# One table set for Exp and Ln, two-input forms of VectorE's small casts, and first statistics on VectorE, in a Mamba block with a routed feed-forward

## The chip, the cores and the metric

The kernel runs on one core of a Trainium2 chip. The metric is the time on the device in microseconds (us), from the start of the program to its end, as the median of several executions. Lower is better. The core has five engines that each run their own queue in order and meet at semaphores: TensorE (PE: matrix products and transposes), VectorE (DVE), ScalarE (ACT: functions from loaded tables), GpSimd (POOL) and SyncE (SP: most of the DMA transfers).

## The reference

The input is 8 sequences of 1024 tokens with 512 channels, all in float32. The kernel computes two residual layers. The first is a selective scan (Mamba) layer, the second a routed feed-forward layer with 8 experts, of which each token uses 2.

```python
xz = einsum('bld,ed->ble', layernorm(x), in_proj_w); x_ssm, z = split(xz)
x_conv = silu(causal_conv4(x_ssm) + conv_b)            # 4 taps per channel
Bm, Cm, d = split(x_conv @ x_proj_w.T)                 # 16, 16 and 1 columns
delta = softplus(d); A = -exp(A_log)                   # 512 channels x 16 states
h = exp(delta * A) * h + delta * Bm * x_conv           # over the 1024 tokens
y = sum_n(h * Cm); y = (y + D * x_conv) * silu(z)
x = x + y @ out_proj_w.T
t = layernorm(x); p = softmax(t @ router_w.T + router_b)
w, i = top_k(p, 2); w = w / (sum(w) + 1e-10)
x = x + sum_k w[k] * (t @ expert_weights[i[k]])
```

## The kernel before

**Tiles.** The 8192 tokens are 16 blocks of 512, two per sequence. A block's activations lie with 128 channels on the partitions and 512 tokens along them, in C = 4 chunks, or with 128 tokens on the partitions, in Q = 4 tiles. `half` is 0 or 1 for the first or second block of a sequence.

**The loop.** `ITERATIONS` is -1 to 18. Iteration `j` runs the scan of block `j`, and between its pieces the preparation of block `p = j + 1` (normalisation, projection, convolution, delta) and the rest of block `r = j - 1` (output projection, residual, second normalisation, router), and the experts of an older group of blocks. The scan is 16 states by 4 chunks, 64 places of a list. All the other work is put between these places by hand, in the tables `POST`, `PREP`, `EXPERTS` and `COMBINE`, where each step has a place such as 43.88. All engines walk the same list, and each issues in this order what belongs to it. So an instruction that waits holds everything behind it on its engine. There is no planner at run time.

**The scan.** For each state, SyncE loads the row of B scaled by delta into `b_ring`, spread over the partitions. GpSimd multiplies it with `xc` into `u`, two chunks at once (L786). ScalarE computes the decay, Exp of `dt` times a per-lane factor, into a PSUM bank (L930). VectorE runs the recurrence `h` (L1094) from the bank and from `u`. TensorE transposes `h` (L1265), and VectorE sums it into `acc` with the C column (L1102), with ScalarE taking the first state (L939). GpSimd may write `u` only when the scan that used its place has run.

**Steps that the change touches.**

- `norm_stat` (ScalarE, L944 to L957) makes mean and sum of squares of a tile: a Copy with accumulation (L952), the scaled mean (L954), a Square with accumulation (L956). GpSimd makes `rstd` by a power and `shift` (`norm_rstd`, L767 to L776), ScalarE applies them (`norm_apply`, L972), TensorE transposes and ScalarE evicts into `xnT` (L979), the input of the projection. For the first block this stands in iteration -1, where no scan runs.
- `silu_x` (L1002 to L1007) applies Silu to the four chunks of `xc`. For even iterations it waits for `edge_added`, VectorE's addition of the convolution over the block's edge (L1122). `silu_z` (L1008 to L1011) does the gate.
- `dt_exp` (L1016 to L1023) makes softplus: Abs (L1019), Exp (L1021), Ln of that plus 1 (L1023). `dt_plus` on VectorE (L1127) adds the maximum with 0, and `b_scale` (L1133) scales the rows of B.
- ScalarE's table loads are automatic: one is put ahead of an activation whose function isn't in the table set at hand. The set with Exp that is chosen does not have Ln.
- `gate_top` (VectorE, L1159 to L1169) casts the two expert indices of each token from integers to `top_lane` (L1162), subtracts the top logit (`below_top`, L1163), and compares with the lane numbers (`pick`, L1167). `gate_sum` is L1173, `row_of` L1174 to L1192 (with `picked_row`, L1187, and a cast into `row_at`, L1192).
- `new_group` (L1193 to L1230) makes the tables of a group of blocks, once for each of 9 groups: a chain of small operations from `tiles_i` (L1204) to `tile_row` (L1224), each waiting for the one before.
- `gate_weights` on GpSimd (L822 to L857) makes the two weights of each token with three powers (L846, L850, L855) and small products (L851 among them).
- `const_step` counts GpSimd's constants at the start; GpSimd, VectorE and TensorE wait for 14 of them.

All other steps are the same in both kernels. The functions that the change touches follow, with the profile's line numbers.

Of the kernel before, what the change touches and what calls it, by code (L numbers as in the profile page):

```python
# [5 lines left out]
def mamba_moe_kernel(nc, x, in_w, conv_w, conv_b, xp_w, a_log, d_param, out_w,  # L6
# [3 lines left out]
    i32 = mybir.dt.int32  # L10
# [4 lines left out]
    P = 128  # L15
# [346 lines left out]
    with ctx:  # L362
        def sb(name, shape, dt=fp32):
            return ctx.enter_context(nc.sbuf_tensor(name, shape, dt))
# [23 lines left out]
        total = sb("total", [P, Q])  # L388
        spread = sb("spread", [P, Q])
# [34 lines left out]
        top_lane = sb("top_lane", [P, Q, TOP])  # L424
# [22 lines left out]
        tiles_i = sb("tiles_i", [P, E], i32)  # L447
        tiles_f = sb("tiles_f", [P, E])
# [3 lines left out]
        row_f = sb("row_f", [P, 1])  # L452
        tile_row = [sb(f"tile_row{i}", [P, 1], i32) for i in range(2)]
# [34 lines left out]
        total_ready = sem("total_ready")  # L488
        stat_ready = sem("stat_ready")
# [57 lines left out]
        GATE_STEPS, WEIGHT_STEPS, TABLE_STEPS = 2 * Q + 2, 15, 14  # L547
# [191 lines left out]
        def _(pool):  # L739
# [5 lines left out]
            nc.gpsimd.memset(minus_one[:], -1.0).then_inc(const_step, 1)  # L745
            nc.gpsimd.memset(mask_before[0][:, 0, :], 0.0).then_inc(const_step, 1)
# [8 lines left out]
            pool.wait_ge(const_step, 11)  # L755
# [6 lines left out]
            pool.wait_ge(const_step, 14)  # L762
# [141 lines left out]
        def _(act):  # L904
# [6 lines left out]
            nc.scalar.dma_start(b_router[:], router_b.rearrange("(a n) -> a n", a=1).to_broadcast([P, E])).then_inc(weights_loaded, 16)  # L911
            act.wait_ge(zeros_ready, 1)
# [3 lines left out]
            def steps_of(j, half, pair, steps):  # L916
                p, r = j + 1, j - 1
                for s in steps:
# [25 lines left out]
                    elif s[0] == "norm_stat":  # L944
                        q = s[1]
                        if p == 0:
                            act.wait_ge(first_loaded[q], 16)
                        else:
                            act.wait_ge(x_loaded[q % 2], 16 * (2 * (p - 1) + q // 2 + 1))
# [3 lines left out]
                        act.wait_ge(total_ready, p * Q + q + 1)  # L953
# [48 lines left out]
                    elif s[0] == "silu_x":  # L1002
                        for c in range(C):
# [3 lines left out]
                            nc.scalar.activation(xc[:, 1 - half, c, :], xc[:, 1 - half, c, :], ACT.Silu, bias=b_conv[:, c:c + 1]).then_inc(xc_ready, 1)  # L1007
                    elif s[0] == "silu_z":  # L1008
                        of = j + s[2]
                        wait_used(act, j, ("z_project", C - 1, s[2]))  # L1010
                        nc.scalar.activation(sz[:, of % 2], sz[:, of % 2], ACT.Silu).then_inc(sz_ready, 1)  # L1011
# [406 lines left out]
```

## Time and profile before

| | before |
|---|---|
| median of 3 runs | 2710.67 us |
| lowest and highest | 2710.31 and 2716.07 us |
| the profiled execution | 2706.66 us, of which 2704.8 us span |
| granted clock of TensorE, mean | 0.946 |

The profile is of one execution, and its span is from the first to the last instruction. The page gives busy time by engine, the chain of waits, the costliest groups of instructions and the DMA queues. Answers on stretches and lines come from the same trace. A busy share is a mean over the whole kernel. "idle before" is the time in which an engine did nothing just before an instruction, with what ended it. L12 is line 12 of the kernel.

### The profile page before, as it was taken

The page shows a single profiled execution, that of the slowest core. Times are in us where ns is not written, and L with a number is a line of the kernel's source. Part 1 is how long each engine was busy: PE and PEld are TensorE (multiplying, and loading weights), DVE is VectorE, ACT ScalarE, POOL GpSimd, SP SyncE. Part 2 cuts the span into 40 slices and gives each one's busy share as a digit, 9 for nine tenths or more (in the row PEclk, how much of TensorE's full clock was granted, in tenths as well). Part 3 has the DMA queues.
Part 4 walks back from the last instruction along what each step waited for, and adds up shares of the span by engine and source line. Part 5 has one row for each costly group of instructions (what it writes and reads, how often), then busy time and mean ns, then how long its engine had stood idle before and what let it go on. Part 6 is the DMA issues. An engine that isn't in the chain of part 4 may idle for free.

```text
span 2704.8 us, 34829 instructions
## 1 busy us (share of the span) xinstructions
PE 2265.1 (84%) x9510; PEld 1308.8 (48%) x9510; DVE 2192.0 (81%) x2888; ACT 1689.7 (62%) x3057; POOL 1792.0 (66%) x1354
## 2 busy tenths in 40 slices
PE   5667777798988888798988889798988889798986
PEld 2435443455545454455545455454545455455432
DVE  1798989899898989899898989989898989878200
ACT  4656575667676686667676676667676676555321
POOL 0556676657576776768686776768686776758351
PEclk9778788899999999999998999999999999999998
DMA  2773421324234454435444444435344353447785
GB/s 92 274 278 110 138 93 43 103 74 133 83 121 116 123 151 111 141 102 160 110 144 123 115 153 110 144 102 168 110 134 136 106 155 106 138 140 195 209 230 144
DMA packets 192572, 366.29 MB, mean 135 GB/s; under 512 B 22912, under 2 KB 22912, under 8 KB 192384
## 3 DMA queue, kind: packets, MB, share of 16 engines
q1 hardware_dynamic: 144272, 263.26, 30.3%
q0 software_dynamic: 28672, 67.13, 11.5%
q10 hardware_dynamic: 19440, 33.69, 3.4%
q8 instruction: 83, 1.36, 0.2%
q14 instruction: 105, 0.86, 0.1%
HBM read 212.73 MB, written 151.26 MB: 135 GB/s over the span
## 4 chain that ended last, share of the span: by engine, by line
PE 32%; DVE 17%; POOL 14%; issue 11%; ACT 5%; DMA 2%; SPq 0%; DVEq 0%; POOLq 0%; ACTq 0%
PE bank L1250 12%; PE bank L1254 11%; PE bank L1265 7%; DVE h L1094 7%; POOL u L786 7%; DVE acc L1102 6%; ACT bank L930 2%; POOL sz L810 2%; DVE xc L1115 2%; PE bank L1245 1%; ACT L930 1%; POOL x_out L884 1%; DVE top_lane L1162 1%; DMA xe<-row_scratch 1%; ACT L1023 1%
## 5 line engine op out<-in xcount | busy, mean ns | idle before, releaser
L786 POOL TENSOR_TENSOR u<-xc,b_ring 128x1024 f32<-128x1024 f32 x512 | 1232.9, 2428 | 605.7 <-DVE h L1094 477.0
L930 ACT ACTIVATE bank<-dt,neg_a 128x512 f32<-128x512 f32 x1024 | 698.0, 687 | 489.3 <-DVE h L1094 434.9
L1265 PE MATMUL bank<-ident,h 128*128 128x128 f32 x4096 | 631.4, 288 | 224.2 <-DVE h L1094 114.4
L1265 PEld LDWEIGHTS bank<-ident,h 128*128 128x128 f32 x4096 | 503.1, 148 | 541.3 <-issue 202.5
L1094 DVE TENSOR_TENSOR_SCAN h<-bank,h_last,u 128x512 f32<-128x512 f32 x512 | 653.4, 1278 | 105.7 <-ACT bank L930 75.2
L1094 DVE TENSOR_TENSOR_SCAN h<-bank,u 128x512 f32<-128x512 f32 x512 | 623.2, 1220 | 110.0 <-ACT bank L930 71.8
L1102 DVE SCALAR_TENSOR_TENSOR acc<-bank,ct,acc 128x512 f32<-128x512 f32 x960 | 699.1, 729 | 6.0 <-PE bank L1265 5.5
L1250 PE MATMUL bank<-w_exp,xeT 128*128 x764 | 375.3, 614 | 51.6 <-ACT xeT L1063 19.2
L1254 PE MATMUL bank<-w_exp,xeT 128*128 x764 | 361.0, 595 | 0.0
L1250 PE MATMUL bank<-xnT,w_in 128*128 128x512 f32 x512 | 257.0, 626 | 21.7 <-DVE acc L1102 19.0
L1254 PE MATMUL bank<-xnT,w_in 128*128 128x512 f32 x512 | 243.3, 598 | 0.0
L1254 PEld LDWEIGHTS bank<-w_exp,xeT 128*128 128x128 f32 x764 | 141.3, 192 | 153.7 <-issue 153.7
L1250 PEld LDWEIGHTS bank<-w_exp,xeT 128*128 128x128 f32 x764 | 133.1, 193 | 169.3 <-issue 168.9
L1115 DVE SCALAR_TENSOR_TENSOR xc<-bank,w_conv,xc 128x511 f32<-128x511 f32 (+2 forms) x192 | 141.1, 741 | 32.2 <-ACT edge L993 31.9
L1070 ACT ACTIVATE ye<-bank 128x512 f32<-128x512 f32 x165 | 96.4, 584 | 101.8 <-PE bank L1254 91.4
L884 POOL DMA_INDIRECT x_out<-result_scratch,rows_of x88 | 143.4, 1630 | 24.8 <-DMA x_out<-result_scratch,rows_of 11.0
L1063 ACT ACTIVATE xeT<-bank 128x512 f32<-128x512 f32 x191 | 110.7, 587 | 77.7 <-PE bank L1265 58.8
L1250 PEld LDWEIGHTS bank<-xnT,w_in 128*128 128x128 f32 x512 | 91.5, 199 | 106.9 <-issue 73.5
L1254 PEld LDWEIGHTS bank<-xnT,w_in 128*128 128x128 f32 x512 | 91.4, 193 | 81.9 <-issue 81.9
L1250 PE MATMUL bank<-w_out,sz 128*128 128x512 f32 x256 | 123.4, 605 | 3.1 <-POOL sz L810 3.1
L1265 PE MATMUL bank<-ident,xe 128*128 128x128 f32 x660 | 104.3, 282 | 24.4 <-DMA xe<-row_scratch 23.7
L1254 PE MATMUL bank<-w_out,sz 128*128 128x512 f32 x256 | 120.4, 592 | 0.0
(156 smaller groups left out, 2305.7 us busy)
## 6 DMA issues: line engine op xcount, KB each, us to landing
b_ring<-b_scratch SPq DMA_DIRECT2D x256, 256.0 KB, 3.7
xe<-row_scratch SPq DMA_DIRECT2D x165, 256.0 KB, 3.0
result_scratch<-ye SPq DMA_DIRECT2D x165, 256.0 KB, 2.8
row_scratch<-x_out ACTq DMA_DIRECT2D x32, 1024.0 KB, 5.6
x<-in_x SPq DMA_DIRECT2D x66, 256.0 KB, 4.6
x_scratch<-x SPq DMA_DIRECT2D x64, 256.0 KB, 2.1
xn<-in_x SPq DMA_DIRECT2D x62, 256.0 KB, 3.2
x_out<-x_scratch SPq DMA_DIRECT2D x44, 256.0 KB, 3.7
```

Source lines behind the costliest of these rows:

```text
L786: nc.gpsimd.tensor_tensor(out=u[:, at:at + 2, :], in0=xc[:, half, 2 * k:2 * k + 2, :], in1=b_ring[:, n % ROWS:n % ROWS + 1, :].to_broadcas ...
L810: nc.gpsimd.tensor_tensor(out=sz[:, 1 - half, c, :], in0=xc[:, 1 - half, c, :], in1=sz[:, 1 - half, c, :], op=ALU.mult).then_inc(y_gated, 1)
L884: nc.gpsimd.indirect_dma_start(x_out[:, q % 2, :], None, res_dram[g % 3][:, :], bass.IndirectOffsetOnAxis(ap=rows_of[g % 3][:, pos * Q + q ...
L930: nc.scalar.activation(decay_bank(j, n, c)[:], dt[:, half, :], ACT.Exp, scale=neg_a[:, c, n:n + 1]).then_inc(decay_ready, 1)
L1063: nc.scalar.activation(xeT[:, tile % 2], ps[:].rearrange("p (k t) -> p k t", k=C), ACT.Copy).then_inc(free, 1)
L1070: nc.scalar.activation(ye_of(tile), ps[:], ACT.Copy).then_inc(free, 1)
L1094: nc.vector.tensor_tensor_scan(out=h[:, n % 2, c, :], data0=decay_bank(j, n, c)[:], data1=u[:, g % UR, :], initial=first, op0=ALU.mult, op ...
L1102: nc.vector.scalar_tensor_tensor(out=acc[:, q, :], in0=hT_bank(k)[:], scalar=ct[:, ip, q, m:m + 1], in1=acc[:, q, :], op0=ALU.mult, op1=AL ...
L1115: nc.vector.scalar_tensor_tensor(out=xc[:, 1 - half, c, away:T], in0=ps[:, 0:T - away], scalar=w_conv[:, c, EDGE - away:TAPS - away], in1= ...
L1250: nc.tensor.matmul(ps, left(k), right(k), start=(k == 0), stop=False)
L1254: last = nc.tensor.matmul(ps, left(k), right(k), start=False, stop=(k == C - 1))
L1265: last = nc.tensor.transpose(ps[:, k * P:(k + 1) * P], tile(k), ident[:])
```

## The change

It does four things.

1. ScalarE's table loads are written by hand. The set `natural_log_exp_and_others`, which holds Exp and Ln, is loaded at the start and after each `silu_x` and `silu_z`; `silu_and_others` is loaded ahead of them, and there ahead of their waits too. A load written by hand takes the place of the automatic ones in the whole kernel.
2. Of VectorE's small operations with one tensor input, `top_lane` is dropped, and `pick` compares with the integer indices in `top_at`. `row_at`, `tiles_i`, `tiles_f`, `past`, `tile_expert` and `tile_row` get forms with a second tensor input (zeros, ones or a constant made at the start). The last two are left out of the diff below; they follow the pattern of `past`, with `ones` and `row_limit` as second input.
3. For the first block, `norm_stat` runs on VectorE with bn_stats and bn_aggr, and two small operations bring mean and sum of squares into the old form.
4. GpSimd makes three more constants at the start, the waits for `const_step` go from 14 to 17, and `gate_top` counts one step less.

```diff
--- before.py
+++ after.py
@@ buffers and constants @@
+        first_stat = sb("first_stat", [P, Q, 6])
+        first_mv = sb("first_mv", [P, Q, 2])
...
-        top_lane = sb("top_lane", [P, Q, TOP])
...
+        whole_tiles = sb("whole_tiles", [P, E], i32)
...
+        row_limit = sb("row_limit", [P, 2])
...
-        GATE_STEPS, WEIGHT_STEPS, TABLE_STEPS = 2 * Q + 2, 15, 14
+        GATE_STEPS, WEIGHT_STEPS, TABLE_STEPS = 2 * Q + 1, 15, 14
@@ GpSimd @@
+            for k in range(2):
+                nc.gpsimd.memset(row_limit[:, k:k + 1], float((k + 1) * REGION - P)).then_inc(const_step, 1)
+            nc.gpsimd.memset(whole_tiles[:], -P).then_inc(const_step, 1)
...
@@ ScalarE @@
+            nc.scalar.preload_act_table_set("natural_log_exp_and_others")
             act.wait_ge(zeros_ready, 1)
...
                     elif s[0] == "norm_stat":
                         q = s[1]
                         if p == 0:
-                            act.wait_ge(first_loaded[q], 16)
-                        else:
-                            act.wait_ge(x_loaded[q % 2], 16 * (2 * (p - 1) + q // 2 + 1))
+                            squared[0] += 1
+                            continue
+                        act.wait_ge(x_loaded[q % 2], 16 * (2 * (p - 1) + q // 2 + 1))
...
                     elif s[0] == "silu_x":
+                        nc.scalar.preload_act_table_set("silu_and_others")
                         for c in range(C):
...
+                        nc.scalar.preload_act_table_set("natural_log_exp_and_others")
                     elif s[0] == "silu_z":
                         of = j + s[2]
+                        nc.scalar.preload_act_table_set("silu_and_others")
                         wait_used(act, j, ("z_project", C - 1, s[2]))
                         nc.scalar.activation(sz[:, of % 2], sz[:, of % 2], ACT.Silu).then_inc(sz_ready, 1)
+                        nc.scalar.preload_act_table_set("natural_log_exp_and_others")
@@ VectorE @@
+                    elif s[0] == "norm_stat" and p == 0:
+                        q = s[1]
+                        dve.wait_ge(first_loaded[q], 16)
+                        nc.vector.bn_stats(out=first_stat[:, q, :], in_=xn_of(p, q)).then_inc(first_half, 1)
+                        dve.wait_ge(first_half, q + 1)
+                        nc.vector.bn_aggr(out=first_mv[:, q, :], in_=first_stat[:, q, :]).then_inc(first_mv_ready, 1)
+                        dve.wait_ge(first_mv_ready, q + 1)
+                        nc.vector.tensor_scalar(mean[:, q:q + 1], first_mv[:, q, 0:1], -1.0, None, ALU.mult).then_inc(mean_ready, 1)
+                        nc.vector.tensor_scalar(spread[:, q:q + 1], first_mv[:, q, 1:2], float(D), None, ALU.mult).then_inc(stat_ready, 1)
...
                     elif s[0] == "gate_top":
...
-                        nc.vector.tensor_copy(top_lane[:], top_at[:, :, 0:TOP]).then_inc(gate_step, 1)
                         nc.vector.tensor_tensor(out=below_top[:], in0=top_logit[:], in1=top_logit[:, :, 0:1].to_broadcast([P, Q, 8]),
                                                 op=ALU.subtract).then_inc(below_ready, 1)
-                        dve.wait_ge(gate_step, r * GATE_STEPS + 2 * Q + 1)
                         first = GROUP_OF[r][1] * Q
...
-                                                in1=top_lane[:].rearrange("p q (k a) -> p q k a", a=1).to_broadcast([P, Q, TOP, E]),
+                                                in1=top_at[:, :, 0:TOP].rearrange("p q (k a) -> p q k a", a=1).to_broadcast([P, Q, TOP, E]),
...
-                        nc.vector.tensor_copy(row_at[:, tiles, :], row_f32[:, tiles, :]).then_inc(rows_ready, 1)
+                        nc.vector.tensor_tensor(out=row_at[:, tiles, :], in0=row_f32[:, tiles, :],
+                                                in1=mask_before[0][:, 0, :].rearrange("p (q k) -> p q k", q=Q), op=ALU.add).then_inc(rows_ready, 1)
...
-                        link(nc.vector.tensor_scalar(tiles_i[:], fill[:], -P, None, ALU.bitwise_and))
-                        link(nc.vector.tensor_copy(tiles_f[:], tiles_i[:]))
+                        link(nc.vector.tensor_tensor(out=tiles_i[:], in0=fill[:], in1=whole_tiles[:], op=ALU.bitwise_and))
+                        link(nc.vector.tensor_tensor(out=tiles_f[:], in0=tiles_i[:], in1=mask_before[0][:, 0, :], op=ALU.add))
...
-                        link(nc.vector.tensor_scalar(past[:, 0, :], tiles_to[:], tile_at[:, 0:1], None, ALU.is_le))
+                        link(nc.vector.scalar_tensor_tensor(out=past[:, 0, :], in0=tiles_to[:], scalar=tile_at[:, 0:1], in1=ones[:, 0:E],
+                                                            op0=ALU.is_le, op1=ALU.mult))
...
```

## Rows read from the trace of the kernel before

**Rows 1.** The page, part 1: busy us, share of the span, instructions.
```profile
PE 2265.1 (84%) x9510; PEld 1308.8 (48%) x9510; DVE 2192.0 (81%) x2888; ACT 1689.7 (62%) x3057; POOL 1792.0 (66%) x1354
```

**Rows 2.** Chain of waits, 1340 to 1385 us: start us, us, what.
```profile
1342.48 1.82 DVE top_lane L1162
...
1372.66 1.28 ACT L1023
```

**Rows 3.** Groups by line: engine, operation, names, shapes | busy us, mean ns | idle before.
```profile
L930 ACT ACT_TABLE_LOAD x47 | 60.3, 1283 | 0.8
...
L1149 DVE TENSOR_TENSOR x<-bank,x 128x512 f32<-128x512 f32 x64 | 44.1, 689 | 42.7 <-PE bank L1254 42.6
...
L1162 DVE CAST top_lane<-top_at 128x8 f32<-128x8 uint32 x16 | 29.1, 1816 | 0.0
...
L1023 ACT ACT_TABLE_LOAD x16 | 20.5, 1283 | 0.3
...
L1204 DVE TENSOR_SCALAR tiles_i<-fill 128x8 int32<-128x8 int32 x9 | 11.1, 1229 | 0.0
...
L1076 DVE MEMSET x_out<- 128x512 f32 x1 | 0.5, 485 | 0.9 <-PEq L1408 0.9
```

**Rows 4.** Busy time by stretch: us, PE, PEld, DVE, ACT, POOL, clock, DMA.
```profile
1340.00:1362.00 22.00, 17.69 (x77) 9.91 (x76) 21.73 (x35) 12.18 (x22) 13.28 (x23) 1.00 0.22 73
```

**Rows 5.** Timeline, 1373 to 1377 us: start us, us, engine, line, operation, names.
```profile
1373.95 0.63 ACT L1023 ACTIVATE sp<-sp 128x512 f32<-128x512 f32 x1
...
1374.68 0.69 DVE L1127 SCALAR_TENSOR_TENSOR dt<-bank,sp 128x512 f32<-128x512 f32 x1 [1.32 <-issue]
...
1376.62 1.22 DVE L1094 TENSOR_TENSOR_SCAN h<-bank,u 128x512 f32<-128x512 f32 x1 [0.48 <-ACT bank L930]
```

**Rows 6.** Waits of VectorE: whole span, then 1340 to 1385: us, times, longest.
```profile
DVE dt L1127 <- issue: 16.4, 13, 1.5
...
DVE h L1094 <- ACT bank L930: 1.8, 2, 1.3
```

**Rows 7.** Timeline of GpSimd, 1226 to 1235 us.
```profile
1226.95 2.35 POOL L786 TENSOR_TENSOR u<-xc,b_ring 128x1024 f32<-128x1024 f32 x1 [0.54 <-DVE h L1094]
...
1234.49 2.36 POOL L786 TENSOR_TENSOR u<-xc,b_ring 128x1024 f32<-128x1024 f32 x1 [1.04 <-DVE h L1094]
```

**Rows 8.** Timeline of ScalarE at two loads ahead of Silu.
```profile
438.69 1.28 ACT L1007 ACT_TABLE_LOAD   x1 [4.72 <-DVE xc L1122]
...
1357.92 1.28 ACT L1007 ACT_TABLE_LOAD   x1 [0.55 <-DVE xc L1122]
```

**Rows 9.** Timeline of GpSimd and VectorE, 1341 to 1343 us.
```profile
1341.92 2.35 POOL L786 TENSOR_TENSOR u<-xc,b_ring 128x1024 f32<-128x1024 f32 x1 [3.63 <-DVE h L1094]
...
1342.40 1.90 DVE L1162 CAST top_lane<-top_at 128x8 f32<-128x8 uint32 x1
```

**Rows 10.** Timeline of GpSimd and VectorE, 1356 to 1358 us.
```profile
1356.99 1.04 POOL L846 TENSOR_TENSOR recip<-prob_sum,minus_one 128x4 f32<-128x4 f32 x1 [0.85 <-DVE prob_sum L1173]
...
1357.67 0.17 DVE L1122 TENSOR_TENSOR xc<-xc,edge_sum 128x12 f32<-128x12 f32 x1
```

**Rows 11.** One line: count, shortest/median/longest ns, first and last start us.
```profile
L1187 DVE TENSOR_TENSOR picked_row<-pick,rank_row x32: 183/190/194, 296.9 to 2594.0; 128x32 f32<-128x32 f32 x32
...
L851 POOL TENSOR_TENSOR top_prob<-top_prob,recip x16: 202/210/236, 297.4 to 2583.1; 128x8 f32<-128x8 f32 x16
```

**Rows 12.** Timeline of ScalarE and VectorE, start to 57 us.
```profile
4.71 1.28 ACT L952 ACT_TABLE_LOAD   x1 [4.71 <-DMA xn<-in_x]
...
11.18 1.52 ACT L972 ACTIVATE xn<-xn,shift,rstd 128x512 f32<-128x512 f32 x2 [1.48 <-POOL shift L776]
...
19.08 1.52 ACT L972 ACTIVATE x<-x,shift,rstd 128x512 f32<-128x512 f32 x2 [1.36 <-POOL shift L776]
...
21.95 0.60 ACT L979 ACTIVATE xnT<-bank 128x512 f32<-128x512 f32 x1 [0.26 <-PE bank L1265]
...
56.78 0.69 DVE L1127 SCALAR_TENSOR_TENSOR dt<-bank,sp 128x512 f32<-128x512 f32 x1 [14.23 <-ACT sp L1023]
```

More of the change, by code:

```diff
@@ L488, in mamba_moe_kernel @@
         total_ready = sem("total_ready")
+        first_half = sem("first_half")
+        first_mv_ready = sem("first_mv_ready")
         stat_ready = sem("stat_ready")
@@ L754, in _ @@
                            allow_small_or_imprecise_dtypes=True).then_inc(const_step, 1)
-            pool.wait_ge(const_step, 11)
+            pool.wait_ge(const_step, 14)
             nc.gpsimd.affine_select(out=ident[:], in_=ident[:], compare_op=ALU.not_equal, fill=1.0, base=0,
@@ L761, in _ @@
                                     pattern=[[0, P]], channel_multiplier=1).then_inc(const_step, 1)
-            pool.wait_ge(const_step, 14)
+            pool.wait_ge(const_step, 17)
             def steps_of(j, half, pair, steps):
@@ L952, in steps_of @@
                         nc.scalar.activation(square[:], xn_of(p, q), ACT.Copy, accum_out=total[:, q:q + 1]).then_inc(total_ready, 1)
-                        act.wait_ge(total_ready, p * Q + q + 1)
+                        act.wait_ge(total_ready, (p - 1) * Q + q + 1)
                         nc.scalar.activation(mean[:, q:q + 1], total[:, q:q + 1], ACT.Copy, scale=-1.0 / D).then_inc(mean_ready, 1)
@@ L1076, in _ @@
             nc.vector.memset(x_out[:, 0, :], 0.0).then_inc(zeros_ready, 1)
-            dve.wait_ge(const_step, 14)
+            dve.wait_ge(const_step, 17)
             def steps_of(j, half, pair, steps):
@@ L1220, in steps_of @@
                         link(nc.vector.tensor_reduce(passed[:], past[:], AX.X, ALU.add))
-                        link(nc.vector.tensor_scalar(tile_expert[g % 2][:], passed[:, 0:1], float(E - 1), None, ALU.min))
+                        link(nc.vector.scalar_tensor_tensor(out=tile_expert[g % 2][:], in0=passed[:, 0:1], scalar=float(E - 1), in1=ones[:, 0:1],
+                                                            op0=ALU.min, op1=ALU.mult))
                         link(nc.vector.scalar_tensor_tensor(out=row_f[:], in0=passed[:, 0:1], scalar=float(CAP), in1=passed[:, 1:2],
                                                             op0=ALU.mult, op1=ALU.subtract))
-                        nc.vector.tensor_scalar(tile_row[g % 2][:], row_f[:], tile_at[:, g % 2:g % 2 + 1], float((g % 2 + 1) * REGION - P),
-                                                ALU.add, ALU.min).then_inc(table_step, 1)
+                        nc.vector.scalar_tensor_tensor(out=tile_row[g % 2][:], in0=row_f[:], scalar=tile_at[:, g % 2:g % 2 + 1],
+                                                       in1=row_limit[:, g % 2:g % 2 + 1], op0=ALU.add, op1=ALU.min).then_inc(table_step, 1)
                         dve.wait_ge(table_step, base + TABLE_STEPS)
@@ L1235, in _ @@
         def _(pe):
-            pe.wait_ge(const_step, 14)
+            pe.wait_ge(const_step, 17)
             def take(j, key):
```

## The prediction

> **What bounds the kernel now.** I read five views in this order. The page's busy shares come first: PE 84% and DVE 81% of the span, so neither is alone the bound [rows 1]. A share is a mean over stages, so the chain of waits comes next. I read it over one block, 1340 to 1385 us. It shows which instruction ended last at each step, and two things in it are no arithmetic. One is a cast of 8 numbers per lane, `top_lane` at L1162, which holds the chain for 1.82 us. The other is a table load of ScalarE ahead of the logarithm at L1023, 1.28 us [rows 2]. Then the grouped lines give how often each occurs and what it costs [rows 3]. The timeline gives what lies beside it. Last, busy time by stretch: VectorE is busy 21.73 of the 22.00 us from 1340 to 1362, around the cast [rows 4], so there its own queue is the bound. What is taken off that queue, or off what it waits for, moves the rest of the block forward. Elsewhere in the block TensorE or GpSimd is late, but each starts on rows that VectorE releases. So I treat a gain as kept unless a neighbour has no room, and look for that neighbour each time.
>
> **Exp and Ln in one table set.** Before, each block loads Ln's table at L1023 (16 loads of 1283 ns) and Exp's again at the next decay, among the 47 loads of L930 [rows 3]. The edit takes both away, 2 x 16 = 32 loads, and leaves those around the two Silu steps. Work on the path, in one block [rows 5]: VectorE has been idle 1.32 us when `dt` (L1127) starts at 1374.68, since it waits for Ln. Ln comes 1.28 us earlier, so L1127 does too. The scan behind it has waited another 0.48 us for the decay that stood behind the second load; that decay is then ready in time. The gain is the wait taken (at most 1.28) plus 0.48, about 1.74 us. The waits of L1127 are 13 and sum to 16.4 us [rows 6]; a few exceed 1.28 (the largest is 1.5), so 16.2 of them goes. With 13 x 0.48 for the decay that is 22.4. Block 0 stands with the start, below, and for the two blocks left I take a decay gap of 0.35 each: 0.7. Sum 23.1. Who is late next: the two scans behind L1127 need `u` of GpSimd. At the like place of the block before, at 1226.95, GpSimd had waited only 0.54 us for the scan before it, so it can follow only 0.54 at once. But it waits 1.04 us at the next such place [rows 7], so I take it that it catches up. Bounds of the term: 13 x 0.54 = 7 if it does not, 23.1 if it does; I take 23.1, as the scan at 1376.62 waits for the decay there, not for `u` [rows 5].
>
> By the Trainium skill, ScalarE: Activation LUTs, What ACT_TABLE_LOAD costs, a switch takes about 1.28 us plus 1.38 us of drain. The rows show the next activation, at 1373.95, 1.29 us behind the start of its load at 1372.66 [rows 2, 5], so they do not show that drain beyond some 0.1 us; by the page's 2.66 us the two loads would be worth 5.3 us to ScalarE, of which VectorE could take at most its own idle time, the same 1.32 + 0.48. The sum goes by the rows.
>
> **Silu's loads by hand.** They stand ahead of the wait now. Where ScalarE waited for `edge_added` before it loaded, the load falls into that wait: at 438.69 it had been idle 4.72 us, and in block 0 about as long; the six others are like 1357.92, 0.55 [rows 8]. Two loads hidden, 2.6 us. The 0.55 in the six I cost at nothing: the chain there runs through GpSimd's gate weights and `u`, not through ScalarE. The loads of Exp after each Silu stay where they were in effect, as the decay comes next anyway.
>
> **The casts.** `top_lane` costs 1.90 us for 8 numbers per lane. It starts 0.48 us after GpSimd's `u` and ends 30 ns after `u` does [rows 9]: it is held until `u` ends. The timeline has it so in 15 blocks of 16. `tiles_i` (L1204) is held likewise in 7 of its 9 places: the nine take 11.1 us, where 9 x 0.17 would be 1.5, so 9.6 of it is holding [rows 3]. The change drops `top_lane`; in its place `below_top` (L1163) comes first, then `pick`, and for `tiles_i` it puts a two-input operation. All of these read two tensors from SBUF. Are they held by `u` too? No row shows it, since `below_top` stands behind the cast and so behind `u`. Bounds: 0 us if they are, 15 x 1.82 + 9.6 = 36.9 us if they are not. The nearest rows are VectorE's two-input operations inside GpSimd's powers, which also read two inputs from SBUF. The addition of `edge_sum` (L1122) at 1357.67 starts 0.68 us into a power of 1.04 and takes its usual 0.17; so do the 7 of that kind and the 15 of L1187 that start inside a power, as none of the 32 of L1187 takes over 194 ns [rows 10, 11]. What holds a cast to the end does not hold these. That they do touch shows in L851: under L1187 it takes up to 236 ns where the least of 16 is 202 [rows 11], 34 ns for an overlap of 0.16. So they take turns, and I take not held. Against it: a power of four numbers computes more than it reads, while `u` reads 1024 numbers a lane all the way. For taking turns I subtract 34 ns for each two-input operation that will stand beside a `u`, 15 x 2 and about 5 in each of 7 groups, 2.2 us: 34.7. Is it kept? TensorE has the time to follow: it is busy 17.69 of the 22.00 us around the cast [rows 4], 4.3 idle for the 1.82. The other conversions (L1192, L1205, L1217 to L1224) stand behind these, and I take 0.2 us in either form: nought.
>
> What the Trainium skill says on it, SBUF — State Buffer, Who interferes with whom: a VectorE instruction with two SBUF inputs contends with a GpSimd instruction that reads SBUF, and the section's rule is an exclusive lock, for the whole instruction. It speaks against this part of the change: by it the casts would bring 0 us, and the total would be that of the first rival. The hold of `top_lane` agrees with it; the 22 operations inside powers do not.
>
> **First block's statistics.** Before, ScalarE waits for x until 4.71, loads a table for 1.28, and runs the four tiles between other work; the last eviction into `xnT` ends at 22.55 [rows 12]. After, VectorE, which does nothing until 30 us, takes them. No row shows bn_stats; nearest is the 128x512 addition of L1149 at 0.69 us, bounds are the memset of that size at 0.49 (L1076) and the scan at 1.22 [rows 3, 5]. With three small operations 0.2 us apart a tile costs 0.69 + 0.6 + 0.04 = 1.33 us. Tiles 0 and 1 are done at 4.71 + 2.66 = 7.4. ScalarE waited 1.48 us for GpSimd's chain ahead of the first L972, so that one starts at 8.9. From the second L972 to the end of its last eviction it is 22.55 - 19.08 = 3.5 us; the same for the first pair gives 12.4. Tiles 2 and 3 are done at 10.0, plus 1.5 = 11.5, so ScalarE is the limit, and another 3.5 us give 15.9. Gain 6.6 us (5.5 to 7.0 over the bounds). The projection also needs w_in, whose load was issued ahead of the first block's work; I take it to be there. Further on in the first block, the loads ahead of the first Exp (L1021) and of Ln are both on the way to `dt` at 56.78, for which VectorE waits 14.23 [rows 12]: 2.6 us. Start together 9.2. Three more memsets on GpSimd, smaller than the 0.49 us one, end before x is there: nought.
>
> **Sum.** 9.2 + 2.6 + 23.1 + 34.7 = 69.6 us off the profiled execution's 2706.66 (span 2704.8 and 1.9 around it) is 2637.1. The median shown, 2710.67, lies 4.0 above that execution, so the forecast is 2641.1, said as 2641.
>
> **Rivals.** First, `u` holds two-input operations as it holds the casts. Then `below_top` and the first operation of `new_group` take over the hold in full, the 34.7 us are lost, and the time is 2676. For it: only `u` reads without pause, and no row shows the pair. Against: the 22 operations in the powers. Second, GpSimd takes over the wait at `dt`: 13 x (1.74 - 0.54) = 15.6 us are lost, 2657. For it: its 0.54 us, and a VectorE that is ahead by another 2 us a block. Against: the scans near `dt` wait for the decay, not for `u` [rows 5]. Third, slower: the loads by hand come on top of the automatic ones instead of in their place. Each block then has two loads more around `silu_x`, where VectorE already waits 1.3 us for the decay behind them [rows 6], and keeps those at `dt`: 16 x 2.57 = 41 us on, and the dt and Silu terms are not had. With the casts' gain at nought, which this case needs, and the start's 6.6 off, it is 2745. It decides as soon as the 16 loads of L1023 are still counted [rows 3]; against it is that an automatic load stands only where the set changes. Fourth, small losses that eat most of it (a later TensorE behind `out_project`), 2700 to 2716.
>
> **How the numbers follow.** Forecast 0.50, first rival 0.27, second 0.12, slower rival 0.04, small losses 0.07. Within 0.2%, or 5.4 us, is about what a measurement of this kernel can tell from no change. The first three are faster, 0.89, with 0.03 of the small losses 0.92; same 0.03; slower 0.04 and 0.01 of the small losses, 0.05. The range runs from a start and dt gain that are 15 us better than worked out (each neighbour that I costed at nought gives a little) to 8 above the first rival: 2626 to 2684. It is wide because the casts have two ends and little between; the forecast's own range is 2628 to 2655.
>
> **What would show it.** Table loads: 32 fewer in all, none directly ahead of the Ln of L1023 or of the decay behind it; L1127's waits under 0.1 us. `xnT` complete near 16 us. `below_top` near 0.2 us in every block if the forecast holds, near 1.9 in 15 of them if the first rival does; likewise the first operation of `new_group`, 0.2 or up to 2.1. Waits of the scan for `u` behind `dt` over 0.5 us would show the second rival. The forecast is wrong if the gained time comes back as a longer wait for TensorE behind `out_project`, which I took to move with VectorE.

## The result, and the profile after

The changed kernel takes 2678.25 us (median of 4 runs, 2675.22 to 2681.76) against 2710.49 before. The ratio is 0.9879, with a 95% interval of 0.9857 to 0.9900. That is 32 us off, where 69.6 were forecast. It is within 3 us of the first rival (2676), in which `u` holds two-input operations as it holds casts. That rival had the mechanism of the casts right. That its total fits so well is in part luck: it kept the 23.1 us for dt, of which some 10 were not had, and put the start 3 us too low. The profiled execution took 2680.73 us, its span is 2678.6.

The page's busy shares of the changed kernel, part 1, answer to [rows 1]:

```profile
PE 2273.4 (85%) x9510; PEld 1317.7 (49%) x9510; DVE 2188.1 (82%) x2888; ACT 1639.6 (61%) x3005; POOL 1792.0 (67%) x1357
```

ScalarE is busy 50 us less. VectorE is busy only 4 us less, though 37 us of holding were to go and only the first statistics, some 4 us, came on. The groups by line of the changed kernel (columns as in [rows 3]) say why:

```profile
L1184 DVE TENSOR_TENSOR below_top<-top_logit 128x32 f32<-128x32 f32 x16 | 29.0, 1814 | 0.0
L1012 ACT ACT_TABLE_LOAD x16 | 20.5, 1283 | 0.3
L1018 ACT ACT_TABLE_LOAD x16 | 20.5, 1283 | 0.3
L1021 ACT ACT_TABLE_LOAD x16 | 20.5, 1283 | 0.3
L1024 ACT ACT_TABLE_LOAD x16 | 20.5, 1283 | 0.3
...
L1225 DVE TENSOR_TENSOR tiles_i<-fill,whole_tiles 128x8 int32<-128x8 int32 x9 | 6.8, 752 | 0.0
...
L920 ACT ACT_TABLE_LOAD x1 | 1.3, 1283 | 4.5 <-issue 4.5
```

There are 65 table loads, 32 fewer, none at Ln or at the decay. But `below_top` (L1184) now takes the 1.81 us on average that `top_lane` took. The timeline of the changed kernel at 1320 us shows the same picture as [rows 9]:

```profile
1320.45 2.36 POOL L794 TENSOR_TENSOR u<-xc,b_ring 128x1024 f32<-128x1024 f32 x1 [3.63 <-DVE h L1107]
...
1320.93 1.93 DVE L1184 TENSOR_TENSOR below_top<-top_logit 128x32 f32<-128x32 f32 x1
1322.78 0.21 DVE L1187 TENSOR_TENSOR pick<-lane,top_at 128x64 f32<-128x64 f32 x1
```

`u` ends at 1322.81, `below_top` at 1322.86. The two-input operation is held as the cast was. `pick` starts only when `u` ends, and takes 0.21 us.

At dt the waits of L1127 [rows 6] are gone: the changed kernel starts `dt` with no idle time in all blocks but the first. What stands behind it is in the timeline of the changed kernel, TensorE, ScalarE and VectorE, 1351 to 1359 us, and answers to [rows 5]:

```profile
1351.79 0.69 DVE L1149 SCALAR_TENSOR_TENSOR dt<-bank,sp 128x512 f32<-128x512 f32 x1
...
1354.95 1.88 PE L1277 MATMUL bank<-w_exp,xeT 128*128 x4
...
1356.93 0.60 ACT L1076 ACTIVATE xeT<-bank 128x512 f32<-128x512 f32 x1 [1.22 <-PE bank L1277]
1357.42 1.30 ACT L939 ACTIVATE bank<-dt,neg_a 128x512 f32<-128x512 f32 x2
...
1358.14 1.22 DVE L1107 TENSOR_TENSOR_SCAN h<-bank,u 128x512 f32<-128x512 f32 x1 [1.14 <-ACT bank L939]
```

The third scan behind `dt` waits 1.14 us for its decay. The decay stands on ScalarE's queue behind the eviction of expert rows into `xeT`, which waits 1.22 us for the product of TensorE that started at 1354.95. The timeline of before, TensorE and ScalarE, at the same place of the same block:

```profile
1376.69 1.88 PE L1254 MATMUL bank<-w_exp,xeT 128*128 x4
...
1378.61 1.06 ACT L1063 ACTIVATE xeT<-bank 128x512 f32<-128x512 f32 x2
...
1380.53 1.98 PE L1250 MATMUL bank<-xnT,w_in 128*128 128x512 f32 x4 [1.32 <-DVE acc L1102]
```

There the product started 0.07 us behind the first scan after `dt` (1376.62, [rows 5]), both evictions went in one go, and TensorE was then idle 1.32 us. In the changed kernel the product starts 1.77 us behind that scan (1353.18): the scans went ahead and TensorE did not. It had no time left: it is busy all 5.00 us around this place, as busy time by stretch shows (changed kernel, columns as in [rows 4]):

```profile
1352.00:1357.00 5.00, 5.00 (x24) 2.99 (x24) 4.79 (x6) 1.65 (x5) 4.53 (x4) 1.00 0.54 111
```

So part of what `dt` gave is paid back at the third scan. The waits over the whole span count it (waiter, releaser: us, times, longest), first before, then after:

```profile
ACT xeT L1063 <- PE bank L1254: 18.3, 4, 5.1
```

```profile
ACT xeT L1076 <- PE bank L1277: 32.7, 16, 6.7
```

There are twelve new waits, one behind each `dt` from the fifth on, of 1.0 to 1.3 us: 15.0 us of ScalarE's time together.

The start, ScalarE and VectorE of the changed kernel, answers to [rows 12]:

```profile
3.83 0.69 DVE L1120 BATCH_NORM_STATS2 first_stat<-xn 128x6 f32<-128x512 f32 x1 [2.42 <-DMA xn<-in_x]
...
7.60 1.52 ACT L981 ACTIVATE xn<-xn,shift,rstd 128x512 f32<-128x512 f32 x2 [1.84 <-POOL shift L784]
...
13.88 0.60 ACT L988 ACTIVATE xnT<-bank 128x512 f32<-128x512 f32 x1 [0.26 <-PE bank L1288]
...
44.61 0.69 DVE L1149 SCALAR_TENSOR_TENSOR dt<-bank,sp 128x512 f32<-128x512 f32 x1 [11.12 <-ACT sp L1036]
```

`xnT` is whole at 14.48 us (22.55 before, 15.9 forecast), and the first `dt` starts at 44.61 instead of 56.78: 12.2 us where 9.2 were forecast.

### The profile page after: what moved, and what is told of

Its sections match the earlier page's. It is cut to its first block, busy times and chain, and to the rows that moved or that the text cites. A ratio compares the mean times of both kernels' runs of the same rounds, so it can differ in the third digit from the quotient of the medians.

```text
span 2678.6 us, 34778 instructions
## 1 busy us (share of the span) xinstructions
PE 2273.4 (85%) x9510; PEld 1317.7 (49%) x9510; DVE 2188.1 (82%) x2888; ACT 1639.6 (61%) x3005; POOL 1792.0 (67%) x1357
## 4 chain that ended last, share of the span: by engine, by line
PE 34%; POOL 18%; DVE 15%; issue 13%; ACT 3%; DMA 2%; SPq 0%; DVEq 0%; POOLq 0%; ACTq 0%
PE bank L1273 12%; PE bank L1277 12%; POOL u L794 10%; PE bank L1288 8%; DVE h L1107 6%; DVE acc L1115 6%; DVE xc L1137 2%; PE bank L1268 2%; POOL sz L818 1%; POOL x_out L892 1%; ACT bank L939 1%; POOL row_scratch L879 1%; DMA xe<-row_scratch 1%; POOL row_scratch L877 1%; PE bank L1350 1%
## 5 line engine op out<-in xcount | busy, mean ns | idle before, releaser
L1288 PE MATMUL bank<-ident,h 128*128 128x128 f32 x4096 | 638.0, 289 | 225.5 <-DVE h L1107 110.5
L1137 DVE SCALAR_TENSOR_TENSOR xc<-bank,w_conv,xc 128x511 f32<-128x511 f32 (+2 forms) x192 | 140.6, 738 | 16.3 <-ACT edge L1002 15.9
```

The costliest lines, as they stand in the source:

```text
L1137: nc.vector.scalar_tensor_tensor(out=xc[:, 1 - half, c, away:T], in0=ps[:, 0:T - away], scalar=w_conv[:, c, EDGE - away:TAPS - away], in1= ...
L1288: last = nc.tensor.transpose(ps[:, k * P:(k + 1) * P], tile(k), ident[:])
```

## Experiments: one part at a time

**Tables alone.** The kernel before, with ScalarE's loads by hand as in the change and nothing else.

```diff
+            nc.scalar.preload_act_table_set("natural_log_exp_and_others")
             act.wait_ge(zeros_ready, 1)
...
                     elif s[0] == "silu_x":
+                        nc.scalar.preload_act_table_set("silu_and_others")
...
+                        nc.scalar.preload_act_table_set("natural_log_exp_and_others")
```

> The kernel before with the table loads by hand alone. Theory A (the terms as the prediction worked them): 23.1 at dt, 2.6 at Silu and 2.6 on the first block's way to dt, 28 us off, ratio 0.9896. Theory B (VectorE's gain at dt is partly given back to what is late next: GpSimd's u, or a decay that stands behind an eviction that waits for TensorE): 1.0 to 1.3 us a block instead of 1.74, 16 to 21 us off, ratio 0.992 to 0.994. In the changed kernel the dt of blocks 3 to 15 came earlier by about 1.3 us more from block to block, with everything in it, which speaks for B.

Measured: 0.9929 of before (0.9915 to 0.9943), 19.3 us off. The theory of a gain partly given back fits. To see where it goes I lined up the 64 scans between one `dt` and the next in the traces of before and of this kernel, in the 12 blocks from the fourth to the last but one, and took the mean of what each scan had gained. The first scan behind `dt` has gained 0.54 us (the decay). The third has lost 0.90 again. The others add up to 0.2, and the next `dt` gains 1.23. So the wait and the decay gave what was worked out (1.77 for 1.74), and half of that was paid back at the third scan: 1.08 us a block is left. The three steps are nearly the same behind each `dt` from the fifth on. The rest is not: at the 27th or the 34th scan a single block moves by up to 1.7 us, either way, in every kernel, so the mean over the blocks is a rough one. The first `dt` of this kernel starts at 52.43 instead of 56.78, 4.35 earlier. But 2.0 of that is lost again before the second. The gain from Silu's hidden loads shows in the rows: in the block of the load at 438.69 the 60th scan behind `dt` has gained 1.28 us, and in the six that are like 1357.92 it has gained 0.52. In five of those six the 61st and 63rd scan lose nearly all of it again. What of it stays in the time can't be told apart.

**Casts alone.** The kernel before, with `top_lane` dropped and the two-input forms.

```diff
-                        nc.vector.tensor_copy(top_lane[:], top_at[:, :, 0:TOP]).then_inc(gate_step, 1)
...
-                        link(nc.vector.tensor_scalar(tiles_i[:], fill[:], -P, None, ALU.bitwise_and))
+                        link(nc.vector.tensor_tensor(out=tiles_i[:], in0=fill[:], in1=whole_tiles[:], op=ALU.bitwise_and))
```

> The kernel before with the two-input forms alone. If a two-input operation is held by u as a cast is (below_top took 1.81 us in the changed kernel, as top_lane did before), only the shorter tiles_i and noise are left: 0 to 5 us off, ratio 0.998 to 1.000. If it is held only because of something else that the change moved, some 35 us off, 0.987.

Measured: 0.9999 (0.9987 to 1.0011). The line of `below_top` in this kernel (count, shortest/median/longest ns):

```profile
L1170 DVE TENSOR_TENSOR below_top<-top_logit x16: 193/1923/1927, 281.5 to 2576.9; 128x32 f32<-128x32 f32 x16
```

It is short only in the last block, where no `u` runs. The whole part is worth nothing that shows here. The hold has moved from one operation to the next.

**First block's statistics alone.** The kernel before, with `norm_stat` of the first block on VectorE.

```diff
                         if p == 0:
-                            act.wait_ge(first_loaded[q], 16)
-                        else:
...
+                            squared[0] += 1
+                            continue
```

> The kernel before with the first block's statistics on VectorE alone (ScalarE's tables automatic). Prediction: the input of the first projection is whole 6.6 us earlier and all of it is kept, 2704. Rival: part of it is lost to another wait of the start (the weights of the projection, or the zeroing of rows), 3 us or less. In the changed kernel the first dt came 12.2 us earlier, of which 2.6 to 3.9 are table loads, so 8 to 9 may be the size here.

Measured: 0.9964 (0.9951 to 0.9977), 9.8 us off. The forecast of 6.6 was small. In its trace the first `dt` starts at 48.79, 8.0 us earlier, so the start explains 8 of it.

The three parts alone make 19.3 + 0.3 + 9.8 = 29 us, the whole change 32. With intervals of 3 to 6 us either way that is the same.

**Ln's loads put back.** The changed kernel with a load ahead of Ln and one behind it.

```diff
+                        nc.scalar.preload_act_table_set("natural_log_exp_and_others")
                         nc.scalar.activation(sp[:], sp[:], ACT.Ln, bias=1.0).then_inc(sp_step, 1)
+                        nc.scalar.preload_act_table_set("natural_log_exp_and_others")
```

> The changed kernel with a table load by hand ahead of Ln and another behind it, so that the two loads that the change took away are back. Prediction's term: 23.1 of dt and 1.3 to 2.6 of the first block come back, 2703. By what the kernel with the tables alone gave (19 us in all, 4 of them ahead of the first dt), 15 to 19 us: 2694 to 2697.

Measured: 0.9922 (0.9908 to 0.9936), 2692.04 us, where the changed kernel has 0.9879. So 0.0043 or 12 us come back, with both intervals together 5 to 19. That is less than the prediction's term in any case, and within the noise of what the tables alone gave. The scans lined up against the changed kernel show the same three steps with the signs turned: -0.5 at the first scan, +0.9 at the third, -1.3 at the next `dt`, and the twelve waits of `xeT` are gone. So the dt term of the prediction, 23.1 us, comes out at some 12 to 15: 12 here, first block included, and 19.3 - 4.35 = 15 with the tables alone.

## Experiments: what holds the small operation

**The same step at another place.** The changed kernel with `gate_top` one scan later in the list.

```diff
-        "gate_top": [31.83],
+        "gate_top": [32.9],
```

> The changed kernel with the step gate_top one scan later in the list (place 32.9 for 31.83), where u has just ended. Theory 1 (the hold is a matter of what GpSimd does at that moment, and VectorE's queue bounds that stretch): below_top takes about 0.2 us instead of 1.81 in nearly every block, and 15 x 1.6 = 24 us go, to about 2652. Theory 2 (VectorE's time there is not the bound): below_top is short but the time stays within 5 us of 2678. Theory 3 (the small operation is slow by itself): below_top stays at 1.8 us.

Measured: 0.9803 (0.9788 to 0.9819), 2659.18 us, 19 us less than the changed kernel. The line of `below_top` in this kernel:

```profile
L1184 DVE TENSOR_TENSOR below_top<-top_logit x16: 179/182/193, 272.7 to 2522.2; 128x32 f32<-128x32 f32 x16
```

It takes 0.18 us in all 16 blocks. GpSimd starts a `u` behind every second scan; behind the other ones it is just ending it. The operation isn't slow, its place was. Of 15 x 1.74 = 26 us taken off VectorE's queue about 19 are kept.

**Probes.** The changed kernel with one more small operation ahead of `below_top`, in a form by block, and a copy inside GpSimd's power.

```diff
+                        if r % 4 == 0:
+                            nc.vector.tensor_reduce(probe[:, :, 0], top_logit[:], AX.X, ALU.add).then_inc(probe_done, 1)
+                        elif r % 4 == 1:
+                            nc.vector.tensor_copy(probe[:], top_logit[:]).then_inc(probe_done, 1)
+                        elif r % 4 == 2:
+                            nc.vector.memset(probe[:], 0.0).then_inc(probe_done, 1)
+                        else:
+                            nc.vector.tensor_scalar(probe[:], top_logit[:], 2.0, None, ALU.mult).then_inc(probe_done, 1)
...
+                        nc.vector.tensor_copy(probe_edge[:], edge_sum[:]).then_inc(probe_edge_done, 1)
                         nc.vector.tensor_tensor(out=xc[:, 1, :, 0:EDGE], in0=xc[:, 1, :, 0:EDGE], in1=edge_sum[:], op=ALU.add).then_inc(edge_added, 1)
```

> The changed kernel with one more small operation of VectorE ahead of below_top, inside GpSimd's u, in a form by block: a tensor_reduce (one input, block 0, 4, ...), a copy (1, 5, ...), a memset (no input, 2, 6, ...), a tensor_scalar (one input, 3, 7, ...); and with a copy of 12 numbers ahead of the edge addition, inside GpSimd's power. By what held top_lane and below_top: copy and tensor_scalar are held until u ends (1.8 us) and reduce and memset take 0.2 with below_top held behind them (1.6). Inside the power: if the copy takes 0.2 there, the power holds nothing, not even what u holds, and it was no measure for u; if the copy is held to the power's end (0.3 us more) while the two-input addition is not, the two forms differ and u is what is different.

The lines of the probes (count, shortest/median/longest ns, first and last start):

```profile
L1194 DVE TENSOR_REDUCE probe<-top_logit x4: 175/178/179, 269.2 to 2083.8; 128x4 f32<-128x32 f32 x4
L1196 DVE COPY probe<-top_logit x4: 1901/1908/1920, 412.2 to 2233.4; 128x32 f32<-128x32 f32 x4
L1198 DVE MEMSET probe<- x4: 85/85/85, 562.9 to 2396.9; 128x32 f32 x4
L1200 DVE TENSOR_SCALAR probe<-top_logit x4: 182/1908/1911, 711.7 to 2541.4; 128x32 f32<-128x32 f32 x4
```

Copy and tensor_scalar are held by `u` (the one of 182 ns stands in the last block, where no `u` runs). A reduction and a fill are not, and `below_top` behind them is, for 1.83 to 1.89 us. The timeline around the power of the same kernel, GpSimd and VectorE:

```profile
1332.80 1.04 POOL L858 TENSOR_TENSOR recip<-prob_sum,minus_one 128x4 f32<-128x4 f32 x1 [0.86 <-DVE prob_sum L1210]
1333.58 0.17 DVE L1150 COPY probe_edge<-edge_sum 128x12 f32<-128x12 f32 x1 [0.23 <-DVE xc L1141]
1333.66 0.16 DVE L1151 TENSOR_TENSOR xc<-xc,edge_sum 128x12 f32<-128x12 f32 x1
```

This shows the prediction's error. A copy, which `u` holds for 1.9 us, runs in 0.17 us inside the power, in all 7 places. By the time these start, 0.78 us into it, the power holds nothing. So the two-input operations that it did not hold said nothing on `u`. What a copy would do in the power's first half microsecond was not tried. No row of the kernel before could have told: its casts into `row_at` stand beside GpSimd's products of 0.2 us, but start just ahead of them, or so late in them that a hold would not show.

**Other operations of GpSimd.** The changed kernel with one more operation of GpSimd on the tile of `u`, ahead of the `u` that holds `below_top`.

```diff
+                        if g == 17 and j >= 1:
+                            if r % 2 == 0:
+                                nc.gpsimd.memset(u[:, at:at + 2, :], 0.0).then_inc(u_probe, 1)
+                            else:
+                                nc.gpsimd.tensor_scalar(u[:, at:at + 2, :], xc[:, half, 2 * k:2 * k + 2, :], 1.0, None, ALU.mult).then_inc(u_probe, 1)
...
+                        if r % 4 >= 2:
+                            nc.vector.tensor_copy(probe[:], top_logit[:]).then_inc(probe_done, 1)
```

> The changed kernel with one more operation of GpSimd on the same 1024 numbers a lane just ahead of the u that holds below_top: by block a fill of the tile (memset, nothing is read) or a product with 1 (tensor_scalar, one input is read). In blocks 0, 1, 4, 5, ... below_top (two inputs) comes first beside it, in the others a copy. Theory 1 (what is held is what reads through the same way): the fill holds neither and the one-input product holds both until it ends. Theory 2 (any long operation of GpSimd on SBUF holds both forms): the fill too. Theory 3 (only GpSimd's two-input operation holds): below_top and copy take 0.2 us beside either.

Its timeline, GpSimd and VectorE, one block of each of the four pairings (the other blocks are alike):

```profile
407.53 2.79 POOL L801 TENSOR_SCALAR u<-xc 128x1024 f32<-128x1024 f32 x1 [3.65 <-DVE h L1116]
408.00 0.62 DVE L1197 TENSOR_TENSOR below_top<-top_logit 128x32 f32<-128x32 f32 x1
...
556.51 0.95 POOL L799 MEMSET u<- 128x1024 f32 x1 [3.73 <-DVE h L1116]
557.01 0.49 DVE L1196 COPY probe<-top_logit 128x32 f32<-128x32 f32 x1
...
705.22 2.79 POOL L801 TENSOR_SCALAR u<-xc 128x1024 f32<-128x1024 f32 x1 [3.64 <-DVE h L1116]
705.69 0.60 DVE L1196 COPY probe<-top_logit 128x32 f32<-128x32 f32 x1
...
856.79 0.95 POOL L799 MEMSET u<- 128x1024 f32 x1 [3.73 <-DVE h L1116]
857.30 0.18 DVE L1197 TENSOR_TENSOR below_top<-top_logit 128x32 f32<-128x32 f32 x1
```

Beside the fill, the copy is held until the fill ends (557.50 and 557.46), and the two-input operation is not held at all. So the two forms are held by different things: the two-input one by operations that read and not by the one that only writes, the copy by that one too. Beside the one-input product both are held, but only until 408.62 and 706.29, about 1.1 us behind its start, and it runs on to 2.79. That fits none of the three theories. The single execution took 2659.19 us, less than the changed kernel, which fits that the holds are shorter or gone.

By the Trainium skill, SBUF — State Buffer, Who interferes with whom: a two-input operation of VectorE contends with a GpSimd operation that reads SBUF and not with one that only writes it, and a copy, a cast or a tensor_scalar may take the shared pair outright. The fill bears both out (0.18 and 0.49 us), and so does `u`. The power and the one-input product did not hold VectorE to their ends, as an exclusive lock for the whole instruction would.

## Experiments: what dt gave, and where it can be had

**The eviction one scan later.** The changed kernel, with the second of the two evictions into `xeT` behind the decay of the third scan.

```diff
-        "rows_evict": [10.85, 15.16, 21.04, 24.76, 30.65, 35.09, 36.81, 45.98, 45.98, 53.32, 64.79, 68.14],
+        "rows_evict": [10.85, 15.16, 21.04, 24.76, 30.65, 35.09, 36.81, 45.98, 46.98, 53.32, 64.79, 68.14],
```

> The changed kernel with one of ScalarE's evictions of expert rows (the second at place 45.98, now 46.98) behind the decay of the third scan after dt instead of ahead of it. Theory 1 (what dt gave is taken back there: in the changed kernel the third scan waited 1.14 us for a decay that stood behind an eviction, which had waited 1.22 us for a product of TensorE): about 0.9 us a block comes back in 11 or 12 blocks, 8 to 11 us off 2678. Theory 2 (TensorE's own work bounds these blocks, and the order of ScalarE's queue does nothing): within 3 us of 2678.

Measured: 0.9864 (0.9850 to 0.9879), 2674.71 us. In the scans lined up against the changed kernel, the third scan behind `dt` gains 0.89 us, the very amount that was lost there, and 0.7 reaches the next `dt`. The waits:

```profile
ACT xeT L1076 <- PE bank L1277: 16.6, 4, 5.3
```

The twelve new ones are gone. The medians differ by 3.5 us, where 11 or 12 blocks at 0.7 us would be some 8. So both kernels were run again side by side:

> The changed kernel itself, on the same chip as the others of this call, 0.988 of before.

> The changed kernel with the eviction at 46.98 alone, beside the changed kernel on one chip. On two chips it came out 0.0015 better, where 0.8 us a block from the profile make 0.003 to 0.004 (8 to 11 us). If the waits at the third scan after dt are what dt's gain was paid back in, 0.984 to 0.985 beside 0.988; if TensorE's work bounds, both the same within 0.001.

Measured: the changed kernel 0.9878 (0.9855 to 0.9901), with the eviction later 0.9865 (0.9841 to 0.9889). Together that is 8 runs of each, with means of 2678.6 and 2674.4. The difference is 4.2 us, 1.3 to 7.1 by the spread of the sixteen if the chips are alike. The rows of the second trace show the same 0.9 us at the third scan. So the place of the loss is shown, and that moving the eviction gives time back. Why the time gains half of what the rows say is open.

**Both moves.** The changed kernel with both.

```diff
-        "gate_top": [31.83],
+        "gate_top": [32.9],
...
-        "rows_evict": [10.85, 15.16, 21.04, 24.76, 30.65, 35.09, 36.81, 45.98, 45.98, 53.32, 64.79, 68.14],
+        "rows_evict": [10.85, 15.16, 21.04, 24.76, 30.65, 35.09, 36.81, 45.98, 46.98, 53.32, 64.79, 68.14],
```

> Both moves together, gate_top at 32.9 and the eviction at 46.98. If the two stand at different places of the block and VectorE's queue is the bound at both, the gains add: 2659 less 8 to 11, 2649. If TensorE takes over, it stays near 2657.

Measured: 0.9760 (0.9742 to 0.9777), 2648.67 us. Against `gate_top` alone (0.9803, 0.9788 to 0.9819) the eviction is worth 0.0043, or 12 us, and here the intervals stand apart. In the scans lined up against that kernel the third one again gains 0.90 us, no more than before. So the rows do not show that the wait costs more here: 4 and 12 lie on both sides of the 8 to 10 us that they give.

**Both moves, casts as they were.** The kernel before with tables by hand, the first statistics on VectorE and the two moves, but with `top_lane` and all the casts.

```diff
-        "gate_top": [31.83],
+        "gate_top": [32.9],
...
                         nc.vector.tensor_copy(top_lane[:], top_at[:, :, 0:TOP]).then_inc(gate_step, 1)
```

> The kernel before with the tables by hand, the first block's statistics on VectorE and the two moves (gate_top at 32.9, the eviction at 46.98), but with its casts as they were. Theory 1 (the form of the small operations is worth nothing, the place is): as the same kernel with the two-input forms, 0.976 of before, 2647, with top_lane at 0.17 us in nearly every block. Theory 2 (a cast is held more than a two-input operation, or the extra operation counts): 16 x 0.15 = 2.4 us or more slower, 0.977 to 0.980.

Measured: 0.9767 (0.9748 to 0.9787), 2647.68 us. The line of `top_lane` in this kernel:

```profile
L1180 DVE CAST top_lane<-top_at x16: 159/164/253, 271.1 to 2512.1; 128x8 f32<-128x8 uint32 x16
```

The cast takes 0.16 us at the new place. The two-input forms are worth nothing that can be measured, at the old place (0.9999) or at the new one. This kernel and the one with both moves are the fastest of the case, some 63 us below the kernel before and some 31 below the changed one.

## Why the prediction was wrong

The range (2626 to 2684) held the time; the forecast (2641) and its own range did not, and the gain was less than half of the forecast. Term by term, forecast and measured alone:

| term | forecast us | measured us, each alone |
|---|---|---|
| casts | 34.7 | 0.3 (-3.0 to 3.5) |
| tables: dt 23.1, Silu 2.6, first block 2.6 | 28.3 | 19.3 (15.5 to 23.0) |
| first block's statistics | 6.6 | 9.8 (6.2 to 13.3) |
| all, the whole change | 69.6 | 32.2 (27 to 39) |

**The casts** are the step that failed. It reads: "The nearest rows are VectorE's two-input operations inside GpSimd's powers", and from them "What holds a cast to the end does not hold these" and "So they take turns, and I take not held". The sentence on what holds a cast compares two different things: casts were seen beside `u`, two-input operations beside powers. No cast stood inside a power, so the power was never shown to hold what `u` holds. The probe put a copy there, and it wasn't held. (The trace has more of them than 22: 23 of L1187 start inside a power, and with the 7 of L1122 that is 30.) The objection was in the text ("a power of four numbers computes more than it reads, while `u` reads 1024 numbers a lane all the way") and was outvoted by the count of 22. Rows of the wrong pair, however many, are no row of the right one. The rule of the Trainium skill (SBUF — State Buffer, Who interferes with whom), by which the casts would bring nothing, had been set aside on them; the casts alone brought 0.3 us. `tiles_i` went from 11.1 to 6.8 us in the profile; it varies with where `u` stands (0.57 to 2.09 us), and in the kernel with the casts alone it took 7.7 us and nothing of the gain shows in the time.

**The dt term** was right in its two parts (1.23 + 0.54 where 1.28 + 0.48 were worked out). It was wrong in "Who is late next", which looked at `u` only. The second rival had the right kind and the wrong neighbour. From the second block on, the scans behind `dt` wait 0.1 us at most for `u`. It was TensorE, by way of ScalarE's own queue, where an eviction waited for it ahead of the third decay: 0.90 to 1.03 us in each of 11 blocks with the tables alone. Taking 11 x 0.97 from 23.1 leaves 12, an estimate that fits the 12 to 15 measured. The bounds of the term, 7 to 23.1, held it; the upper one was taken. The slack that was used up is TensorE's idle time, 1.32 us in the block shown. The sign that the prediction names for a late TensorE did not see it: the wait behind `out_project` grew by only 2 us (42.6 to 44.9, [rows 3]).

**Silu's loads** do fall into the wait, and the scan behind gains 1.28 us where the prediction has it, but whether 2.6 us of it are in the time is not shown. The six that it costed at nothing do gain 0.5 us, and five of them lose it again within three scans. **The start** was small by 3 us (12.2 for 9.2). bn_stats took 0.69 us as estimated, but x was there at 3.83, not at 4.71: ScalarE had been issuing transfers until then, and its wait hid the landing. With the small operations overlapping, a tile costs 1.07 us and not 1.33. **The slower rival** fell with the 65 loads.

**The clock** may hold a part of what is missing, and nothing here separates it. The mean granted clock of TensorE is 0.936 to 0.942 in the eight runs of the changed kernel and 0.940 to 0.948 in those of the kernel before, and among runs of one kernel a lower one goes with a longer time (2707.1 us at 0.947, 2717.7 at 0.940).

## What to carry to other kernels

A row can stand for an operation that the trace does not show only if the known effect is seen in that row too: before "A is not held beside X" is used for "A is not held beside Y", look for something that Y holds and see it held beside X. A small operation that takes ten times its time is cured by its place in the queue first, one scan later here, and the form may not matter at all. When a wait is taken off, list what the next few instructions wait for on every engine's queue, evictions that stand ahead of the next decay included. Here the gain was paid back there, and moving one eviction gave most of it back in the rows.

## What the runs showed of the hardware

VectorE's operations with two inputs in SBUF, its copies, casts and tensor_scalar are held by a GpSimd product of 1024 numbers a lane until it ends: 1.83 to 1.93 us for 0.16 to 0.19. A reduction (0.18), a fill (0.09) and the search for the top 8 (0.17, 17 places of the kernel before) are not, nor is an operation with one tensor in PSUM and one in SBUF (L1102, 0.72 to 0.75 us at the 421 places of the kernel before where it starts inside a `u`). A GpSimd fill holds a copy (0.49 us) and not a two-input operation (0.18). A GpSimd power of 1.04 us does not hold a copy that starts 0.78 us into it (0.17) or two-input operations that start 0.46 us into it or later (at most 0.19). A one-input product of 2.79 us lets both go about 1.1 us behind its start. Why it lets go so early is open. That one-input product took longer than the two-input one on the same numbers, 2.79 against 2.36 us.

From the start of a table load to the start of the next activation it is 1.29 or 1.30 us at all 97 loads of the kernel before.
